# Fused macaron block on one core: tile 13's weighted values get the projections' bank, and VectorE's order in the last batch changes

## The chip, the core and the metric

The kernel runs on one core of a Trainium2 chip. The metric is the device time of one execution in microseconds (us), the median of several runs. Four engines matter: TensorE (PE), VectorE (DVE), ScalarE (ACT) and GpSimd (POOL). SyncE (SP) issues the DMAs. Each engine works through its own instructions in program order and meets the others only at semaphores.

## What is computed

A macaron block: half a feed-forward, attention, half a feed-forward, each on a layer-normed input and added to x. Both factors of every product of the feed-forward are first rounded to FP4 in blocks of 16.

```python
def fp4_quant_dequant(x):            # blocks of 16 along the last dim
    scale = jnp.maximum(jnp.max(jnp.abs(xb), axis=-1, keepdims=True) / 6.0, 1e-12)
    q = _GRID[jnp.searchsorted(_MID, jnp.abs(xb / scale))] * jnp.sign(xb) * scale
def fp4_linear(x, w): return einsum('bsk,nk->bsn', fp4_quant_dequant(x), fp4_quant_dequant(w))
def ffn(x):                          # H = 256, I = 704
    return fp4_linear(silu(fp4_linear(x, w_gate)) * fp4_linear(x, w_up), w_down)
def attn(x):                         # causal, one head of 256
    return softmax(mask((x Wq) (x Wk)^T / 16)) (x Wv)
x = x + 0.5 * ffn(layernorm(x))      # x: 4 x 2048 x 256, float32
x = x + attn(layernorm(x))
x = x + 0.5 * ffn(layernorm(x))
```

## The kernel before

x stays in SBUF for the whole kernel as 64 tiles of 128 rows, 16 to a batch (`TB = 16`, `NT = 64`, `B = 4`). Three phases follow each other: the first feed-forward (to about 404 us of the trace), attention (404 to 852), the second feed-forward. The feed-forwards go by pairs of tiles; q counts the pairs, and `NP = 32` is the first pair of the second one.

**Attention goes by slots.** All 16 slots of a batch stand in a row, and the order of each engine within a slot s is written out by hand in `pe_slot`, `dve_slot`, `act_slot` and `pool_slot`. In slot s:

- PE makes one projection product for a later group of four tiles (`pe_aux`, L1918 and L1925), the scores of tile s in up to four chunks of 512 keys (`pe_scores`, L1940), and the weighted values of tile s - 3 (`pe_pv`, L1952: 3(t + 1) products for tile t). In slots 0 and 2 of a batch the projection stands last.
- DVE turns the scores into a bias (`dve_softmax`: maxima L1445, mask L1443, L1448, L1450), takes the low half of the projection (`dve_aux_lo`, L1432) and adds the weighted values of tile s - 3 to x (`dve_attention_add`: L1457, L1459, L1463).
- ACT takes the projection's high half (`act_aux_hi`, L942) and the exponentials twice, as float16 (`act_p_hi`, L959) and as float32 (`act_exp`, L950).
- POOL subtracts the one from the other (`pool_p_lo`, L680). SP transposes both halves by DMA (`sp_p_T`, L516), which the weighted values three slots later read.

Slots 16, 17 and 18 of a batch are also slots 0, 1 and 2 of the next: the scores there belong to the next batch's first tiles, the weighted values to tiles 13, 14 and 15. The last batch has neither scores nor projections there; PE runs the first gate and up products of the second feed-forward in between (`pe_gate_up`, L1905).

**PSUM** has eight banks of 512 columns. Scores lie in banks 0 to 5 (`score_base` alternates 0 and 2 or 3), projections in bank 7 (`ps_a`) or 5 (`ps_b`), weighted values in bank 6, except those of tiles 0 and 2 (bank 2) and of the very last tile (bank 7); `out_bank` says which. Weighted values of one bank wait until DVE has added the tile that had it before (`added_before`, semaphore `o_add`). Two score tiles share banks, so `pe_scores` waits ahead of one chunk (`EXP_FIRST`) until the exponentials of the tile before are done (`p_exp`): chunk 3 of tile 12, chunk 0 of tile 13 (its chunks go 2, 3, 0, 1), chunk 2 of tile 14, chunk 0 of tile 15.

**The second feed-forward's first pairs are prepared in the last batch.** For pair NP + k, with `X_SLOT = (7, 9, 11, 13)`: mean and squares on ACT in slot X_SLOT[k]; z on ACT a slot later; in slot X_SLOT[k] + 2 DVE finds the block maxima and splits the scales (six instructions, L1096, L1109, L1113, L1124, L1128, L1132; called "the maxima" below) and POOL scales (`pool_x_y`, L634); in slot X_SLOT[k] + 3 ACT rounds (`act_x_n`, L824, right after the exponentials); in slot X_SLOT[k] + 4 (11 and 13, for pairs NP and NP + 1) DVE makes the codes and multiplies (L1136, L1140 and two of L1155; "the codes" below), and SP transposes them (`sp_x_T`, L437), behind the two transpositions of that slot's probabilities. The multiplication of NP + 1 reuses the buffer and waits for the landed transposition of NP. The first `dve_h` (L1166) of the second feed-forward waits for the last transposed probabilities, whose place it writes over, and the third gate and up product waits for it.

Of the kernel before, what the change touches and what calls it, by code (L numbers as in the profile page):

```python
# [5 lines left out]
def macaron_block_kernel(nc, x_in, wq_in, wk_in, wv_in, wg_in, wu_in, wd_in, out):  # L6
# [11 lines left out]
    B, T, D = x_in.shape  # L18
    F = wg_in.shape[0]
    NT = B * T // P  # L20
    TB = T // P
    NP = NT // 2
# [5 lines left out]
    GT = 4  # L28
    NG = TB // GT
# [33 lines left out]
    with ctx:  # L63
# [136 lines left out]
        ps = ctx.enter_context(nc.psum_tensor("ps", [P, 8, 512], f32))  # L200
# [4 lines left out]
        ps_m = ps[:, 7, :]  # L205
        ps_s = ps[:, 0:6, :].rearrange("p a c -> p (a c)")
        ps_o = [ps[:, k, 0:D] for k in (6, 2, 7)]
        ps_a, ps_b = ps[:, 7, :], ps[:, 5, :]
        ps_a0 = [ps[:, k, :] for k in (1, 2, 4, 5)]


# [73 lines left out]
        X_SLOT = (7, 9, 11, 13)  # L285
# [37 lines left out]
        def aux_first(s):  # L323

            return s % TB not in (0, 2)

        def scores_first(s):

            return s % TB in SCORES_FIRST

        def aux_bank(s):

            return ps_b if s % TB < 2 * GT and s % 2 else ps_a

        NCHUNK = chunks_before(TB)
# [17 lines left out]

        def out_bank(b, i):

            if b == B - 1 and i % TB == TB - 1:
                return 2
            return 1 if i % TB in (0, 2) else 0

# [23 lines left out]
        def next_slot(s):  # L383

            nxt = s % TB // GT + 1
            return (NS - 1, 0) if nxt == NG else (nxt, nxt % 2)
# [747 lines left out]
        def dve_x_c(q):  # L1134
            V.wait_ge(x_n, q + 1)
            V.tensor_scalar(xc, xn, 0.25 * CODE, 0.125 * CODE, ALU.mult, ALU.add).then_inc(x_c, 1)  # L1136

        def dve_x_g(q):
            V.wait_ge(x_c, q + 1)
            V.tensor_scalar(xc.bitcast(i16), xc.bitcast(i16), ROUND_CODE, ROUND_CODE, ALU.add, ALU.subtract  # L1140
                            ).then_inc(x_g, 1)

        def dve_x_q(q, pl, done=None):

            if pl == 0:
                V.wait_ge(x_g, q + 1)
                if x_alone(q):
                    V.wait_ge(x_sl, splits_alone(q))
                else:
                    V.wait_ge(h_sl, q - 2)  # L1150
                if done is not None:
                    V.wait_ge(x_T[done[1]], done[0] * 16 + 16)
            s = ((xsh, xsl)[pl] if x_alone(q) else jpl[:, pl * JW + 2 * HB:(pl + 1) * JW]
                 ).rearrange("p (t b) -> p t b", t=2)
            i = V.tensor_tensor(xq.rearrange("p (t l j b) -> p l t j b", t=2, l=2, j=BL)[:, pl],  # L1155
                                xc.rearrange("p (t j b) -> p t j b", t=2, j=BL),
                                s.unsqueeze(2).to_broadcast([P, 2, BL, XB]), ALU.mult)
            if pl == 1:
                i.then_inc(x_q, 1)
# [305 lines left out]
        def dve_slot(b, s, last=False):  # L1465
            g, q, t = b * NG + s // GT, b * TB + s, s - LAG

            def aux_lo_part():
                if has_next(s, last):
                    dve_aux_lo((g + 1) * GT + s % GT, s % GT, *next_slot(s), aux_bank(s))  # L1470

            def add_part():
                if t >= 0:
                    dve_attention_add(b, t, (b * TB + t) * D)

            if aux_first(s) and not scores_first(s):
                aux_lo_part()
            if has_scores(s, last):
                dve_softmax(q, s, b * NCHUNK + chunks_before(s))
            if not aux_first(s):  # L1480
                add_part()
            if not aux_first(s) or scores_first(s):
                aux_lo_part()
            if aux_first(s) and s <= 2 * GT:
                add_part()
            to_make, making = z_group(b, s + 1, last), z_group(b, s, last)
            if to_make is not None:
                dve_z_stats(to_make, to_make * (GT * D))
            if making is not None:
                dve_z(making, making * (GT * D))  # L1490

            for q in range(3):
                if last and s == X_SLOT[q] + 2:
                    dve_x_amax(NP + q)
                    dve_x_s(NP + q)
                    dve_x_rin(NP + q)
                    dve_x_sd(NP + q)
                    dve_x_sh(NP + q)
                    dve_x_sl(NP + q)
                if last and q < 2 and s == X_SLOT[q] + 4:  # L1500
                    dve_x_c(NP + q)
                    dve_x_g(NP + q)
                    dve_x_q(NP + q, 0, (NP // 2 - 1 + q, 1 - q))
                    dve_x_q(NP + q, 1)
            if aux_first(s) and s > 2 * GT:
                add_part()

        def dve_attention(dve):
            V.memset(wait_holder[:, 1:2], 0.0).then_inc(o_add, 1)
# [446 lines left out]
        def pe_slot(b, s, last=False):  # L1956
            g, q, t, i = b * NG + s // GT, b * TB + s, s - LAG, s % TB

            def aux():
                if has_next(s, last):  # L1960
                    a = (g + 1) * GT + s % GT
                    if s == 0:
                        nc.tensor.wait_ge(res, NT)
                    elif i == 1:
                        nc.tensor.wait_ge(p_exp, q - 1)
                        nc.tensor.wait_ge(aux_lo, a - 1)
                    elif 1 <= i <= 2 * GT:
                        nc.tensor.wait_ge(aux_lo, a - 1)
                    else:
                        nc.tensor.wait_ge(aux_lo, a)  # L1970
                    pe_aux(a, s % GT, next_slot(s)[0], aux_bank(s))

            def weighted_values():
                if t >= 0:
                    if added_before(b, t) >= 0:
                        nc.tensor.wait_ge(o_add, added_before(b, t) + 2)
                    if out_bank(b, t) == 2:
                        nc.tensor.wait_ge(aux_lo, B * NG * GT)
                    if t % GT == 0:
                        nc.tensor.wait_ge(aux_lo, (b * NG + t // GT + 1) * GT)  # L1980
                    if t == GT:
                        nc.tensor.wait_ge(keys_v, b * 16 + 16)
                    pe_pv(b, t)

            if aux_first(s):
                aux()
            if has_scores(s, last):
                if not isinstance(q, int) or q >= 2:
                    nc.tensor.wait_ge(p_exp, q - 1)
                if i % GT == 0:  # L1990
                    nc.tensor.wait_ge(aux_lo, g * GT + KT)
                if i == 2 * GT + 1:
                    nc.tensor.wait_ge(aux_lo, g * GT + GT)
                if i == GT:
                    nc.tensor.wait_ge(keys_z, (b + 1) * (16 * KT))
                pe_scores(i, q)
            weighted_values()
            if not aux_first(s):
                aux()
# [110 lines left out]
```

## Time and profile before

| | |
|---|---|
| time before, median of 3 runs | 1189.51 us (1189.47 to 1190.81) |
| the profiled execution's own time | 1191.1 us |
| its span | 1189.3 us |
| PE busy | 1153.1 us, 97% |
| DVE busy | 977.3 us, 82% |
| ACT busy | 791.0 us, 67% |
| POOL busy | 536.4 us, 45% |
| mean granted clock of TensorE | 0.997 |

Times in the rows are microseconds from the span's start. A timeline row is a run of like instructions of one engine: start, length, engine, line, form and count, and in brackets the idle time before it with what ended it. The length of a row of PE ends with the last product's drain: where two runs follow without a gap, the second starts 0.16 us before the first one's printed end.

### The profile page before, as it was taken

The numbers are of one execution on the slowest core, as the hardware profiler recorded it, in microseconds if no ns is written. First come the engines' busy times: TensorE is split into PE (matmuls) and PEld (weight loads), VectorE is DVE, ScalarE is ACT, GpSimd is POOL, SyncE is SP. The second block draws the span as 40 slices with busy tenths as digits, with TensorE's granted clock in tenths as the row PEclk, the third lists the DMA queues.
The fourth block names the chain that finished last, engine by engine and source line by source line (L and its number), as shares of the span: only waits on it lengthen the run. The fifth ranks groups of instructions, "written<-read, shape, count | busy, mean of one in ns | idle before, by whom it ended". The sixth has DMA issues, their size and how long they took to land.

```text
span 1189.3 us, 23657 instructions
## 1 busy us (share of the span) xinstructions
PE 1153.1 (97%) x7707; PEld 752.7 (63%) x7707; DVE 977.3 (82%) x2639; ACT 791.0 (67%) x1554; POOL 536.4 (45%) x532
## 2 busy tenths in 40 slices
PE   3799999999999999999999999999999999999998
PEld 2366666666666666776676667666666666666666
DVE  7999999999999775566548655763899999999996
ACT  7787888788775455344535443665688878888862
POOL 2355454454453154435444443454355555555531
PEclk9999999999999999999999999999999999999999
DMA  7555655664664465747565656556275556566565
GB/s 188 112 113 114 122 111 110 129 130 101 126 106 79 104 116 101 131 92 123 94 122 113 109 99 122 104 100 121 43 112 117 113 111 126 112 112 116 123 112 136
DMA packets 463275, 134.58 MB, mean 113 GB/s; under 512 B 441808, under 2 KB 462416, under 8 KB 463184
## 3 DMA queue, kind: packets, MB, share of 16 engines
q1 hardware_dynamic: 462096, 132.44, 58.6%
q10 hardware_dynamic: 1088, 1.05, 0.3%
q8 instruction: 42, 0.69, 0.2%
q14 instruction: 49, 0.40, 0.1%
HBM read 11.34 MB, written 8.39 MB: 17 GB/s over the span
## 4 chain that ended last, share of the span: by engine, by line
PE 61%; DVE 3%; issue 2%; ACT 1%; DMA 1%; POOL 0%; SPq 0%; DVEq 0%; ACTq 0%; POOLq 0%
PE ps L1905 19%; PE ps L1952 13%; PE ps L1940 13%; PE ps L1861 10%; PE ps L1918 3%; PE ps L1925 3%; DMA arena<-arena 1%; DVE arena L1445 1%; DVE arena L1432 0%; ACT arena L950 0%; PE ps L1852 0%; DVE arena L1236 0%; ACT arena L942 0%; DVE arena L1414 0%; DVE x_sb L1246 0%
## 5 line engine op out<-in xcount | busy, mean ns | idle before, releaser
L1905 PE MATMUL ps<-wguT,arena 128*128 128x512 f16 (+1 forms) x2304 | 479.5, 363 | 5.4 <-DMA arena<-arena 2.5
L1905 PEld LDWEIGHTS ps<-wguT,arena 128*128 128x128 f16 x2304 | 225.6, 98 | 226.5 <-DMA wguT<-arena 3.9
L645 POOL TENSOR_TENSOR arena<-arena 128x704 f32<-128x704 f32 x128 | 193.5, 1512 | 198.1 <-DVE arena L1179 197.6
L1861 PE MATMUL ps<-wdT,arena 128*128 128x256 f16 x2176 | 259.2, 274 | 4.6 <-DMA arena<-arena 4.3
L1861 PEld LDWEIGHTS ps<-wdT,arena 128*128 128x128 f16 x2176 | 213.1, 98 | 44.7 <-issue 4.3
L680 POOL TENSOR_TENSOR arena<-arena 128x128 f16<-128x128 f32 (+7 forms) x64 | 143.9, 2249 | 207.1 <-ACT arena L950 117.9
L959 ACT ACTIVATE arena<-ps,arena,cst 128x128 f16<-128x128 f32 (+7 forms) x64 | 80.5, 1258 | 171.4 <-DVE arena L1450 168.6
L1952 PE MATMUL ps<-arena 128*128 128x256 f16 x1632 | 188.7, 273 | 1.7 <-DVE x_sb L1463 1.6
L1940 PE MATMUL ps<-arena 128*128 128x512 f16 (+3 forms) x960 | 187.1, 347 | 1.1 <-ACT arena L950 1.1
L1952 PEld LDWEIGHTS ps<-arena 128*128 128x128 f16 x1632 | 158.8, 98 | 27.1 <-DVE x_sb L1463 3.1
L837 ACT ACTIVATE arena<-arena 128x704 int16<-128x704 f32 x128 | 100.3, 784 | 87.8 <-POOL arena L645 87.5
L830 ACT ACTIVATE arena<-ps,cst 128x704 f32<-128x704 f32 x128 | 107.6, 840 | 66.4 <-PE ps L1905 59.9
L1940 PEld LDWEIGHTS ps<-arena 128*128 128x128 f16 x960 | 91.0, 98 | 88.4 <-ACT arena L950 2.3
L1166 DVE SCALAR_TENSOR_TENSOR arena<-ps,cst,arena 128x704 f32<-128x704 f32 x128 | 117.2, 915 | 21.9 <-PE ps L1905 9.6
L1445 DVE TENSOR_REDUCE arena<-ps 128x1 f32<-128x512 f32 (+3 forms) x160 | 96.1, 608 | 23.8 <-PE ps L1940 21.6
L1236 DVE TENSOR_TENSOR arena<-arena 128x1408 f16<-128x1408 f16 x128 | 113.7, 889 | 0.2
L634 POOL TENSOR_TENSOR arena<-arena 128x512 f32<-128x512 f32 x64 | 69.0, 1078 | 98.0 <-DVE arena L1113 98.0
L1170 DVE TENSOR_REDUCE arena<-arena 128x44 f32<-128x704 f32 x128 | 112.1, 875 | 0.3
L843 ACT ACTIVATE arena<-arena 128x704 f16<-128x704 int16 x128 | 100.2, 783 | 2.4
L1432 DVE SCALAR_TENSOR_TENSOR arena<-ps,arena 128x512 f16<-128x512 f32 x64 | 43.8, 686 | 60.6 <-ACT arena L942 60.5
L950 ACT ACTIVATE arena<-ps,arena,cst 128x128 f32<-128x128 f32 (+7 forms) x64 | 80.0, 1251 | 9.7 <-POOL arena L680 9.7
L1463 DVE SCALAR_TENSOR_TENSOR x_sb<-ps,arena,x_sb 128x256 f32<-128x256 f32 x64 | 31.0, 484 | 61.3 <-PE ps L1952 59.7
(131 smaller groups left out, 1342.7 us busy)
## 6 DMA issues: line engine op xcount, KB each, us to landing
out_dram<-x_sb SPq DMA_DIRECT2D x32, 256.0 KB, 2.7
x_sb<-in_L_attn_x_dram SPq DMA_DIRECT2D x30, 256.0 KB, 3.4
arena<-arena SPq DMA_TRANSPOSE x384, 3.5
arena<-arena SPq DMA_DIRECT2D x8, 256.0 KB, 2.7
arena<-arena SPq DMA_DIRECT2D x4, 512.0 KB, 3.0
arena<-in_L_ffn_w_down_dram SPq DMA_DIRECT2D x1, 704.0 KB, 6.7
arena<-in_L_ffn_w_up_dram SPq DMA_DIRECT2D x1, 640.0 KB, 5.5
x_sb<-in_L_attn_x_dram ACTq DMA_DIRECT2D x2, 256.0 KB, 6.1
```

The costliest lines, as they stand in the source:

```text
L645: g.tensor_tensor(hy[u].rearrange("p (j b) -> p b j", j=BL), h[u].rearrange("p (b j) -> p b j", j=BL), hri[u].unsqueeze(2).to_broadcast([P ...
L680: nc.gpsimd.tensor_tensor(pq[k][1][:, 0:w], prob[:, 0:w], pq[k][0][:, 0:w], ALU.subtract).then_inc(p_lo, 1)
L830: nc.scalar.activation(sg[u], ps_gate[u], ACT.Silu, scale=cst[:, C_G:C_G + 1]).then_inc(h_silu, 1)
L837: nc.scalar.activation(hn[u], hy[u], ACT.Copy, scale=CELLS, bias=-0.5).then_inc(h_n, 1)
L1166: V.scalar_tensor_tensor(h[u], ps_up[u], cst[:, C_U:C_U + 1], sg[u], ALU.mult, ALU.mult).then_inc(h_h, 1)
L1170: V.tensor_reduce(ham[u], h[u].rearrange("p (b j) -> p b j", j=BL), axis=AX.X, op=ALU.max, apply_absolute_value=True).then_inc(h_amax, 1)
L1236: V.tensor_tensor(hq[u].rearrange("p (l j b) -> p l j b", l=2, j=BL), hc[u].rearrange("p (j b) -> p j b", j=BL).unsqueeze(1).to_broadcast( ...
L1445: m = V.tensor_reduce(scmax[:, c:c + 1], ps_s[:, c0 + c * GW:c0 + end], axis=AX.X, op=ALU.max)
L1861: i = nc.tensor.matmul(ps_dn[w % 2], hT[w][:, c * P:(c + 1) * P], wdT[:, k, :], start=(s == 0), stop=(s == len(DOWN_STEPS) - 1))
L1905: i = nc.tensor.matmul(psf[:, 1536 * u + lo:1536 * u + hi], xv[:, u, xl, kt, :], wguT[:, wl, lo // P:hi // P, kt, :], start=(s == 0), stop ...
L1940: m = nc.tensor.matmul(ps_s[:, c0:c0 + w], y[:, k, yl, qc:qc + P], zT[:, k, zl, k0:k0 + w], start=(s == 0), stop=(s == KT * 3 - 1))
L1952: m = nc.tensor.matmul(ps_o[out_bank(b, i)], pT[color(i)][pl][:, k, :], vs[:, vt, vl, :], start=(s == 0), stop=(s == len(steps) - 1))
```

## The change

Two edits. First, the weighted values of tile 13 of every batch go to bank 7 in place of bank 6. In slot 16 they then need no addition of tile 12; they wait for the projections of slot 15 to have left bank 7. The projection product of slot 16 goes to bank 4 (`ps_c`) and waits for the exponentials of tile 15, whose scores had that bank; the projection of slot 18 waits for the addition of tile 13. In the last batch tile 15 now waits for tile 13's addition. Second, in the last batch DVE makes the codes at the head of slots 11 and 13 and no longer behind the softmax, and in slots 9, 11 and 13 its addition precedes the maxima.

```diff
--- before.py
+++ after.py
@@ -205,7 +205,7 @@
         ps_m = ps[:, 7, :]
         ps_s = ps[:, 0:6, :].rearrange("p a c -> p (a c)")
         ps_o = [ps[:, k, 0:D] for k in (6, 2, 7)]
-        ps_a, ps_b = ps[:, 7, :], ps[:, 5, :]
+        ps_a, ps_b, ps_c = ps[:, 7, :], ps[:, 5, :], ps[:, 4, :]
         ps_a0 = [ps[:, k, :] for k in (1, 2, 4, 5)]
 
 
@@ -330,6 +330,8 @@
 
         def aux_bank(s):
 
+            if s == TB:
+                return ps_c
             return ps_b if s % TB < 2 * GT and s % 2 else ps_a
 
         NCHUNK = chunks_before(TB)
@@ -353,7 +355,7 @@
 
         def out_bank(b, i):
 
-            if b == B - 1 and i % TB == TB - 1:
+            if i % TB == TB - 3 or (b == B - 1 and i % TB == TB - 1):
                 return 2
             return 1 if i % TB in (0, 2) else 0
 
@@ -1473,6 +1475,12 @@
                 if t >= 0:
                     dve_attention_add(b, t, (b * TB + t) * D)
 
+            for k in range(2):
+                if last and s == X_SLOT[k] + 4:
+                    dve_x_c(NP + k)
+                    dve_x_g(NP + k)
+                    dve_x_q(NP + k, 0, (NP // 2 - 1 + k, 1 - k))
+                    dve_x_q(NP + k, 1)
             if aux_first(s) and not scores_first(s):
                 aux_lo_part()
             if has_scores(s, last):
@@ -1489,6 +1497,8 @@
             if making is not None:
                 dve_z(making, making * (GT * D))
 
+            if aux_first(s) and s > 2 * GT:
+                add_part()
             for q in range(3):
                 if last and s == X_SLOT[q] + 2:
                     dve_x_amax(NP + q)
@@ -1497,13 +1507,6 @@
                     dve_x_sd(NP + q)
                     dve_x_sh(NP + q)
                     dve_x_sl(NP + q)
-                if last and q < 2 and s == X_SLOT[q] + 4:
-                    dve_x_c(NP + q)
-                    dve_x_g(NP + q)
-                    dve_x_q(NP + q, 0, (NP // 2 - 1 + q, 1 - q))
-                    dve_x_q(NP + q, 1)
-            if aux_first(s) and s > 2 * GT:
-                add_part()
 
         def dve_attention(dve):
             V.memset(wait_holder[:, 1:2], 0.0).then_inc(o_add, 1)
@@ -1968,6 +1971,10 @@
                         nc.tensor.wait_ge(aux_lo, a - 1)
                     else:
                         nc.tensor.wait_ge(aux_lo, a)
+                    if s == TB:
+                        nc.tensor.wait_ge(p_exp, q)
+                    if s == TB + 2:
+                        nc.tensor.wait_ge(o_add, b * TB + TB - 1)
                     pe_aux(a, s % GT, next_slot(s)[0], aux_bank(s))
 
             def weighted_values():
@@ -1975,7 +1982,7 @@
                     if added_before(b, t) >= 0:
                         nc.tensor.wait_ge(o_add, added_before(b, t) + 2)
                     if out_bank(b, t) == 2:
-                        nc.tensor.wait_ge(aux_lo, B * NG * GT)
+                        nc.tensor.wait_ge(aux_lo, min((g + 1) * GT, B * NG * GT))
                     if t % GT == 0:
                         nc.tensor.wait_ge(aux_lo, (b * NG + t // GT + 1) * GT)
                     if t == GT:
```

PE's queue in slot 16 of the first batch, before: the scores of the next batch's tile 0, the weighted values of tile 13, the projection.

```order
L1940 MATMUL ps<-arena 128x128 [waits aux_lo,exp_done]
L1940 MATMUL ps<-arena 128x128 x5
L1952 MATMUL ps<-arena 128x256 [waits prob_hi_landed_1,attention_added]
L1952 MATMUL ps<-arena 128x256 x27
L1952 MATMUL ps<-arena 128x256 [waits prob_lo_landed_1]
L1952 MATMUL ps<-arena 128x256 x13
L1918 MATMUL ps<-arena,m_sb 128x512 [waits z_T_landed,aux_lo]
L1918 MATMUL ps<-arena,m_sb 128x512 x5
```

And after:

```order
L1943 MATMUL ps<-arena 128x128 [waits aux_lo,exp_done]
L1943 MATMUL ps<-arena 128x128 x5
L1955 MATMUL ps<-arena 128x256 [waits prob_hi_landed_1,aux_lo]
L1955 MATMUL ps<-arena 128x256 x27
L1955 MATMUL ps<-arena 128x256 [waits prob_lo_landed_1]
L1955 MATMUL ps<-arena 128x256 x13
L1921 MATMUL ps<-arena,m_sb 128x512 [waits z_T_landed,exp_done,aux_lo]
L1921 MATMUL ps<-arena,m_sb 128x512 x5
```

Nothing has moved; the weighted values have lost the wait `attention_added`, and the projection has gained `exp_done`.

DVE's queue in slot 11 of the last batch, before, from the low half of the projection on (the softmax's last row is L1450; the addition of tile 8 follows behind the maxima, L1096 to L1132):

```order
L1432 SCALAR_TENSOR_TENSOR arena<-ps,arena 128x2x256 [waits aux_hi]
L1445 TENSOR_REDUCE arena<-ps 128x1 [waits scores] x2
L1443 TENSOR_TENSOR ps<-ps,mask 128x128 [waits scores]
L1445 TENSOR_REDUCE arena<-ps 128x1 [waits scores_masked]
L1448 TENSOR_REDUCE arena<-arena 128x1 [waits chunk_max]
L1450 TENSOR_SCALAR arena<-arena,cst 128x1 [waits scores_max]
L1136 TENSOR_SCALAR arena<-arena 128x512 [waits x_cells]
L1140 TENSOR_SCALAR arena<-arena 128x512 [waits x_codes]
L1155 TENSOR_TENSOR arena<-arena 128x2x256 [waits x_T1_landed,x_slo,x_g]
L1155 TENSOR_TENSOR arena<-arena 128x2x256
L1096 TENSOR_REDUCE arena<-arena 128x32 [waits x_z]
```

And after:

```order
L1138 TENSOR_SCALAR arena<-arena 128x512 [waits x_cells]
L1142 TENSOR_SCALAR arena<-arena 128x512 [waits x_codes]
L1157 TENSOR_TENSOR arena<-arena 128x2x256 [waits x_T1_landed,x_slo,x_g]
L1157 TENSOR_TENSOR arena<-arena 128x2x256
L1434 SCALAR_TENSOR_TENSOR arena<-ps,arena 128x2x256 [waits aux_hi]
L1447 TENSOR_REDUCE arena<-ps 128x1 [waits scores] x2
L1445 TENSOR_TENSOR ps<-ps,mask 128x128 [waits scores]
L1447 TENSOR_REDUCE arena<-ps 128x1 [waits scores_masked]
L1450 TENSOR_REDUCE arena<-arena 128x1 [waits chunk_max]
L1452 TENSOR_SCALAR arena<-arena,cst 128x1 [waits scores_max]
L1459 RECIPROCAL arena<-arena 128x1 [waits exp_done]
```

The four instructions of the codes now stand ahead of the projection's low half and of the softmax of tile 11, and the addition (L1459) follows the softmax at once. Slot 13 moves in the same way, without a projection; there the first multiplication waits for `x_T0_landed`, the transposition of pair NP.

## Rows read from the trace of the kernel before

**Rows 1.** The page: busy time and share of the span by engine.

```profile
PE 1153.1 (97%) x7707; PEld 752.7 (63%) x7707; DVE 977.3 (82%) x2639; ACT 791.0 (67%) x1554; POOL 536.4 (45%) x532
```

**Rows 2.** PE's waits in total: microseconds, times, longest.

```profile
PE ps L1952 <- DVE x_sb L1463: 1.6, 4, 0.6
```

**Rows 3.** Timeline of slot 16, first batch: PE, then DVE and ACT.

```profile
494.99 0.50 PE L1940 MATMUL ps<-arena 128*128 128x128 f16 x6
495.81 4.76 PE L1952 MATMUL ps<-arena 128*128 128x256 f16 x42 [0.33 <-DVE x_sb L1463]
...
495.27 0.48 DVE L1463 SCALAR_TENSOR_TENSOR x_sb<-ps,arena,x_sb 128x256 f32<-128x256 f32 x1 [1.18 <-PE ps L1952]
...
496.00 0.20 ACT L950 ACTIVATION_READ_ACCUMULATOR arena<-ps,arena,cst 128x1 f32 x1
```

**Rows 4.** Timeline of PE, last batch, slots 12 to 14, then slot 16.

```profile
786.80 4.58 PE L1940 MATMUL ps<-arena 128*128 128x512 f16 x24
791.46 3.45 PE L1952 MATMUL ps<-arena 128*128 128x256 f16 x30
794.75 2.11 PE L1940 MATMUL ps<-arena 128*128 128x512 f16 x12
797.72 2.76 PE L1940 MATMUL ps<-arena 128*128 128x512 f16 x12 [0.86 <-ACT arena L950]
...
803.92 5.02 PE L1940 MATMUL ps<-arena 128*128 128x512 f16 x24
...
822.96 4.76 PE L1952 MATMUL ps<-arena 128*128 128x256 f16 x42 [0.65 <-DVE x_sb L1463]
```

**Rows 5.** Timeline of DVE, last batch, slot 11 into slot 12.

```profile
784.28 0.69 DVE L1432 SCALAR_TENSOR_TENSOR arena<-ps,arena 128x512 f16<-128x512 f32 x1 [4.24 <-ACT arena L942]
...
787.46 0.28 DVE L1136 TENSOR_SCALAR arena<-arena 128x512 f16<-128x512 int16 x1
...
788.78 0.68 DVE L1096 TENSOR_REDUCE arena<-arena 128x32 f32<-128x512 f32 x1
...
791.32 1.88 DVE L1445 TENSOR_REDUCE arena<-ps 128x1 f32<-128x512 f32 x3
```

**Rows 6.** Timeline of ACT, last batch, slots 10 to 13.

```profile
782.16 0.62 ACT L824 ACTIVATE arena<-arena 128x512 int16<-128x512 f32 x1
...
790.62 0.20 ACT L950 ACTIVATION_READ_ACCUMULATOR arena<-ps,arena,cst 128x1 f32 x1
...
797.47 0.20 ACT L950 ACTIVATION_READ_ACCUMULATOR arena<-ps,arena,cst 128x1 f32 x1
...
801.69 1.85 ACT L959 ACTIVATE arena<-ps,arena,cst 128x1792 f16<-128x1792 f32 x1 [2.53 <-DVE arena L1450]
...
805.17 0.20 ACT L950 ACTIVATION_READ_ACCUMULATOR arena<-ps,arena,cst 128x1 f32 x1
```

**Rows 7.** Timeline of POOL, last batch, slots 10 and 12.

```profile
782.40 2.87 POOL L680 TENSOR_TENSOR arena<-arena 128x1408 f16<-128x1408 f32 x1 [3.79 <-ACT arena L950]
...
797.80 3.35 POOL L680 TENSOR_TENSOR arena<-arena 128x1664 f16<-128x1664 f32 x1 [1.53 <-DMA arena<-arena]
```

**Rows 8.** Timeline: four of L1414 beside POOL, and four alone.

```profile
411.98 2.25 DVE L1414 TENSOR_SCALAR arena<-x_sb,arena 128x256 f32<-128x256 f32 x4
...
412.93 1.15 POOL L680 TENSOR_TENSOR arena<-arena 128x512 f16<-128x512 f32 x1 [2.00 <-ACT arena L959]
...
503.14 1.37 DVE L1414 TENSOR_SCALAR arena<-x_sb,arena 128x256 f32<-128x256 f32 x4
```

**Rows 9.** SP's transposition of pair NP, issue to landing, us min/median/max.

```profile
795.58 1.60 SPq L437 DMA_TRANSPOSE arena<-arena  x1
...
DMA to landing us min/median/max: 3.6/3.6/3.6
```

**Rows 10.** Timeline of PE and DVE where the second feed-forward begins.

```profile
827.56 10.97 PE L1905 MATMUL ps<-wguT,arena 128*128 128x512 f16 x54
...
833.71 0.95 DVE L1166 SCALAR_TENSOR_TENSOR arena<-ps,cst,arena 128x704 f32<-128x704 f32 x1 [5.40 <-DMA arena<-arena]
```

## The prediction

> **What bounds the kernel now.** I read the page first: PE is busy for 1153.1 us, 97% of the span [rows 1]. So a change pays only where PE stands still. PE's waits in total say that its weighted values waited 1.6 us for DVE's additions, in 4 places [rows 2]. Each wait costs some 0.16 us more than its printed idle time, the drain that otherwise overlaps the next run. The timelines place them, with one more for ACT:
>
> - In slot 16 of the first batch the weighted values of tile 13 start at 495.81; the scores before them end at 494.99 + 0.50 - 0.16 = 495.33, so 0.48 us are lost, to the addition of tile 12 that runs from 495.27 [rows 3]. Batches 2 and 3 show the same.
> - In the last batch the same wait loses 0.81 us at 822.96. Slot 12 loses 0.24 at 791.46 (against 786.80 + 4.58 - 0.16) to the addition of tile 8, slot 13 loses 1.02 at 797.72 (against 794.75 + 2.11 - 0.16 = 796.70) to the exponentials of tile 12 [rows 4]. Those come late because DVE ran codes, maxima and addition from 787.46 to 791.32 before it began the softmax of tile 12 [rows 5].
>
> **Bank 7 for tile 13.** Batches 1 to 3: the wait of 0.48 us goes. What is late next? The projections of slot 15 left bank 7 a slot earlier. The projection of slot 16 would start at 499.92 and needs the exponentials of tile 15, done at 496.20 [rows 3], 3.7 us of room. The wait of slot 18 on the addition of tile 13 has a whole slot. Gain 3 x 0.48 = **1.44 us**. In the last batch the 0.81 us buys nothing: the third gate and up product, at 827.56 + 2 x 3.57 = 834.70, already starts on the heels of DVE's first h, done at 833.71 + 0.95 = 834.66 [rows 10]. That h waits for the transposed probabilities of tile 15, a chain that begins at the scores of tile 15, before slot 16. I take 0.
>
> **The new order in slot 11.** Taken by instruction counts it is a gift: the codes (1.32 us, 787.46 to 788.78) move into the 4.24 us in which DVE waited for the projection's high half [rows 5]; the softmax of tile 12 starts 1.32 us sooner. But the codes start only when ACT's rounding is done, 782.16 + 0.62 = 782.78, and that stands right behind the exponentials of tile 10; and so does POOL's subtraction, which runs from 782.40 to 785.27 [rows 6, 7]. Does DVE run beside it? The nearest rows are four L1414, also a TENSOR_SCALAR from SBUF to SBUF: 1.37 us alone, 2.25 us where POOL's L680 began 0.01 us before the last of them; that one (issued at 412.94) ended at 414.23, 0.15 us after POOL's 414.08 [rows 8]. It was held until POOL had finished. The Trainium skill says the same (SBUF — State Buffer, section Who interferes with whom): a VectorE instruction in a two-port mode and a GpSimd one exclude each other for the whole instruction, whoever comes first. The trace agrees by its 0.88 us. In the kernel before, the codes ran at 787.46 and 801.58, when POOL was idle; the change moves them under POOL's longest instructions.
>
> So the first code ends at 785.26 + 0.15 = 785.41, and DVE is through with the four at 786.45 instead of being free at 784.28: everything behind, projection and softmax of tile 11, is **2.17 us late**. On from there:
>
> - Exponentials of tile 11: done at 790.82 + 2.17 = 792.99 [rows 6]. Chunk 3 of tile 12's scores waits for them, at 793.04; before, it stood at 790.87. Its products take 0.35, so the weighted values of tile 9 start at 793.39, and the scores of tile 13 3.29 later at 796.68, chunk 0 at 798.63.
> - Softmax of tile 12: starts at 791.32 + 2.17 - 1.32 = 792.17, 0.85 late; exponentials done at 797.67 + 0.85 = 798.52. PE's chunk 0 just meets them. PE is 798.63 - 797.72 = **0.91 us late** here; the waits of 0.24 and 1.02 are gone, in vain.
>
> **Slot 13.** The same again, with tile 12's subtraction: POOL starts it 0.13 after the exponentials, at 798.65, and needs 3.35, to 802.00 [rows 7]. ACT's rounding ends near 799.1, so the codes are held; the first ends at 802.14, all four by 803.18. Softmax of tile 13, whose scores have long been there: 3.03 us when it waits for nothing (0.60 for each 512 columns, 0.34 for 256, 0.32 for the mask, 0.73 + 0.19 + 0.25 to the bias), so the exponentials start at 806.21 instead of 801.69 and are done at 805.36 + 4.52 = 809.88 [rows 6]. Chunk 2 of tile 14 stood at 803.92 + 12 x 0.216 = 806.51 and could now start at 807.41; it waits until 809.94. PE is **3.43 us late**, and so are the scores of tile 15 and the chain to the first h that sets the second feed-forward's start.
>
> **Sum**: + 3.43 - 1.44 = + 2.0 us. The span goes from 1189.3 to 1191.3. The profiled execution took 1191.1 us against a median of 1189.51; I carry the difference over: **1191.5 us**. Each step of the chain can be off by 0.1 to 0.2, the sum by 0.5.
>
> **Rivals.**
>
> - *A: POOL does not hold the codes.* For it speaks that L1414 is float32 and the codes are 2-byte, so no row shows this very pair. Then slot 11 gains 0.24 + 1.02 = 1.26. But slot 13 has a wait of its own: the multiplication of pair NP + 1 needs the transposition of pair NP, issued at 795.58 and landed 3.6 later, at 799.2 [rows 9]. The softmax of tile 13 starts at 800.0, its exponentials end 1.4 later, at 806.8, and chunk 2 of tile 14, now due at 805.25, loses 1.55. PE + 0.29, in all - 1.44 + 0.29 = - 1.1: 1188.4 us.
> - *B: as meant*, neither hold nor landing counts: - 1.44 - 1.26 = - 2.7, 1186.8 us. Against it speaks the 3.6 us of the row. By the Trainium skill's fixed cost of about 2.0 us for a DMA (DMA: Bandwidth & Descriptors, on its two cost components) the data would land at 797.6 and A would become B; the row, for this very transfer, decides.
> - *C: slower by more.* In slot 9 the maxima now stand behind the addition and end at 773.6, while POOL's subtraction for tile 9 begins at 773.8. If they slip by 0.2 us, POOL holds the last of them until 776.4, and the projection's low half, due at 776.08, is 0.4 late; the loop of ACT and DVE carries that to slot 11. + 2.4, 1191.9 us; with a second hold of the small DVE instructions behind POOL up to 1192.6.
> - *D: the banks are not free*: the bank change moves the wait instead of removing it. The 3.7 us above speak against it; + 3.4, 1192.9 us.
>
> **Chances.** Forecast 0.72, A 0.10, B 0.04, C 0.11, D 0.03. A measurement of this kernel tells about 0.2% (2.4 us) from no change, that is below 1187.1 or above 1191.9. Of the forecast's 0.72 I put 0.12 above that bound, since it lies only 0.4 away; of C 0.07; with D 0.22 slower. Faster is B alone, 0.04. Same 0.74. The forecast's own range is 1190.8 to 1192.2; with A and C the range runs from 1188.3 to 1192.6.
>
> **What would show it.** Right: in the last batch the first code's row (L1138 there) is far longer than 0.28 us and ends with POOL's subtraction, twice; PE waits for ACT ahead of 128-column scores of tile 12 (some 2.3 us) and in the scores of tile 14 (2.5 us); no wait of PE for DVE's addition is left in slot 16 of batches 1 to 3. Wrong: codes of 0.28 us at 782.8 (then A, if PE waits 1.5 us in tile 14, or B, if it does not), or a new wait ahead of the projection in slot 16 (D).

## The result, and the profile after

| | before | after |
|---|---|---|
| median | 1189.61 us (22 runs) | 1192.29 us (22 runs) |
| lowest to highest | 1189.4 to 1191.39 | 1190.74 to 1194.73 |
| the profiled execution | 1191.1 us, span 1189.3 | 1192.3 us, span 1190.5 |
| ratio after / before | | 1.0018, interval 1.0012 to 1.0024 |

The change makes the kernel slower by an amount at the edge of what can be told: the ratio stands for 2.1 us (1.4 to 2.9), the medians lie 2.7 apart, the two profiled executions 1.2. These differ because the runs fall into groups: before has 15 at 1189.4 to 1189.8 and 7 at 1190.8 to 1191.4, after has 9 at 1190.7 to 1191.4, 9 at 1192.3 to 1192.6 and 4 at 1193.5 to 1194.7. The medians of the first groups lie 1.4 us apart and those of the second 1.2; more runs of after lie in the higher groups, which makes up the rest. The traces have the difference between a kernel's first two groups ahead of attention; so I also count from PE's first wait in attention to the first down product of the second feed-forward. In the timelines of PE these two rows are, before:

```profile
407.61 1.47 PE L1918 MATMUL ps<-arena,m_sb 128*128 128x512 f16 x6 [0.48 <-DVE arena L1432]
...
856.10 2.02 PE L1861 MATMUL ps<-wdT,arena 128*128 128x256 f16 x17 [0.28 <-DMA arena<-arena]
```

and after (all lines have moved by 2 or 3):

```profile
407.69 1.47 PE L1921 MATMUL ps<-arena,m_sb 128*128 128x512 f16 x6 [0.47 <-DVE arena L1434]
...
857.33 2.02 PE L1864 MATMUL ps<-wdT,arena 128*128 128x256 f16 x17 [0.29 <-DMA arena<-arena]
```

That is 448.49 us before and 449.64 after: **+ 1.15 us** by this count, which holds one execution of each.

The page after, to be read against [rows 1]: PE does the same work, and DVE is busy for 4.5 us more, though it has the same 2639 instructions.

```profile
PE 1152.3 (97%) x7707; PEld 752.6 (63%) x7707; DVE 981.8 (82%) x2639; ACT 790.8 (66%) x1554; POOL 536.0 (45%) x532
```

Where DVE's 4.5 us are is seen in its timeline of slots 10 to 13 of the last batch, against [rows 5]:

```profile
781.40 2.59 DVE L1138 TENSOR_SCALAR arena<-arena 128x512 f16<-128x512 int16 x1 [2.78 <-ACT arena L826]
784.02 0.29 DVE L1142 TENSOR_SCALAR arena<-arena 128x512 int16<-128x512 int16 x1
784.35 0.76 DVE L1157 TENSOR_TENSOR arena<-arena 128x512 f16<-128x512 f16 x2
785.03 0.68 DVE L1434 SCALAR_TENSOR_TENSOR arena<-ps,arena 128x512 f16<-128x512 f32 x1
...
797.81 3.07 DVE L1138 TENSOR_SCALAR arena<-arena 128x512 f16<-128x512 int16 x1 [1.81 <-ACT arena L826]
```

and in POOL's, against [rows 7]:

```profile
780.98 2.86 POOL L682 TENSOR_TENSOR arena<-arena 128x1408 f16<-128x1408 f32 x1 [3.79 <-ACT arena L952]
...
797.39 3.34 POOL L682 TENSOR_TENSOR arena<-arena 128x1664 f16<-128x1664 f32 x1 [0.39 <-issue]
```

The first code took 0.28 us before; now it takes 2.59 and 3.07 us. It ends at 783.99 and 800.88, each time 0.15 us after POOL's subtraction (783.84, 800.73). The two excesses, 2.31 and 2.79, more than make up the page's 4.5 us. PE then waits twice for ACT's exponentials, and no longer for DVE's addition. Its timeline in slots 12 to 16 of the last batch, against [rows 4]:

```profile
791.61 0.51 PE L1943 MATMUL ps<-arena 128*128 128x128 f16 x6 [2.18 <-ACT arena L952]
791.96 3.44 PE L1955 MATMUL ps<-arena 128*128 128x256 f16 x30
795.23 4.84 PE L1943 MATMUL ps<-arena 128*128 128x512 f16 x24
...
808.66 2.44 PE L1943 MATMUL ps<-arena 128*128 128x512 f16 x12 [2.40 <-ACT arena L952]
...
814.87 5.34 PE L1943 MATMUL ps<-arena 128*128 128x512 f16 x24
820.05 9.01 PE L1955 MATMUL ps<-arena 128*128 128x256 f16 x81
828.89 10.86 PE L1908 MATMUL ps<-wguT,arena 128*128 128x512 f16 x54
```

The 81 products are tiles 12 and 13 in one run: the wait in slot 16 is gone. The same in the first batch, against [rows 3], where the projection (L1921) follows without a wait too:

```profile
495.06 0.50 PE L1943 MATMUL ps<-arena 128*128 128x128 f16 x6
495.40 4.75 PE L1955 MATMUL ps<-arena 128*128 128x256 f16 x42
499.99 0.38 PE L1921 MATMUL ps<-arena,m_sb 128*128 128x512 f16 x1
```

Scores of tile 15 stand at 814.87 in place of 812.71, 2.16 us late. At the second feed-forward's first down product only 1.15 are left. What comes between is POOL's last subtraction and the first `dve_h`. Before, the subtraction began at

```profile
823.49 4.07 POOL L680 TENSOR_TENSOR arena<-arena 128x2048 f16<-128x2048 f32 x1 [5.30 <-ACT arena L950]
```

and `dve_h` 6.15 us after its end, at 833.71 [rows 10]. After, POOL and then DVE:

```profile
825.65 4.07 POOL L682 TENSOR_TENSOR arena<-arena 128x2048 f16<-128x2048 f32 x1 [5.30 <-ACT arena L952]
...
834.91 0.95 DVE L1168 SCALAR_TENSOR_TENSOR arena<-ps,cst,arena 128x704 f32<-128x704 f32 x1 [5.26 <-DMA arena<-arena]
```

That is 5.19 us: the last transposed probabilities came 0.96 us sooner behind POOL. What set this is not known.

### The profile page after: what moved, and what is told of

Same layout as the page of the kernel before. It is cut to its first block, busy times and chain, and to the rows that moved or that the text cites. A ratio compares the mean times of both kernels' runs of the same rounds, so it can differ in the third digit from the quotient of the medians.

```text
span 1190.5 us, 23660 instructions
## 1 busy us (share of the span) xinstructions
PE 1152.3 (97%) x7707; PEld 752.6 (63%) x7707; DVE 981.8 (82%) x2639; ACT 790.8 (66%) x1554; POOL 536.0 (45%) x532
## 4 chain that ended last, share of the span: by engine, by line
PE 60%; DVE 4%; ACT 1%; issue 1%; DMA 1%; SPq 0%; DVEq 0%; ACTq 0%
PE ps L1908 19%; PE ps L1955 13%; PE ps L1943 12%; PE ps L1864 10%; PE ps L1921 3%; PE ps L1928 3%; DVE arena L1447 1%; DMA arena<-arena 1%; ACT arena L952 1%; DVE arena L1434 0%; DVE arena L1138 0%; PE ps L1855 0%; DVE ps L1445 0%; DVE arena L1238 0%; DVE arena L1452 0%
```

## The experiments

"By the trace" is the count from PE's first wait in attention to the first down product, less the 448.49 of before. The kernel before ran beside each group: 1189.75 us (26 runs) beside the first four experiments, 1189.87 (23) beside the next four, 1189.60 (21) beside the last three.

| version | median us (runs) | ratio to before, interval | by the trace |
|---|---|---|---|
| after | 1192.29 (22) | 1.0018 (1.0012 to 1.0024) | + 1.15 |
| banks alone | 1187.55 (11) | 0.9979 (0.9970 to 0.9988) | - 2.30 |
| DVE's order alone | 1193.24 (9) | 1.0024 (1.0014 to 1.0034) | + 3.56 |
| after, POOL waits for the codes | 1187.94 (11) | 0.9983 (0.9974 to 0.9992) | - 2.10 |
| the same, pair transposed first | 1186.32 (6) | 0.9968 (0.9956 to 0.9980) | - 3.57 |
| bank 7 in the last batch alone | 1189.21 (11) | 0.9993 (0.9984 to 1.0002) | - 0.56 |
| banks alone, gates wait | 1188.47 (11) | 0.9989 (0.9980 to 0.9998) | - 1.55 |
| after, only slot 11's codes moved | 1194.17 (7) | 1.0039 (1.0026 to 1.0051) | + 3.86 |
| after, only slot 13's codes moved | 1194.08 (5) | 1.0037 (1.0023 to 1.0051) | + 3.92 |
| banks and additions first | 1199.09 (5) | 1.0073 (1.0059 to 1.0087) | + 10.29 |
| banks and codes first | 1191.42 (11) | 1.0017 (1.0008 to 1.0026) | + 0.97 |
| banks in batches 1 to 3 alone | 1188.13 (11) | 0.9988 (0.9979 to 0.9997) | - 1.64 |

### The two edits apart

Banks alone: the change without its edits in `dve_slot`.

> The bank change alone, VectorE's order as before. Theory (VectorE's codes held behind GpSimd's subtraction cost the time): no hold here, so the time falls by 3 x 0.48 us, about 1.4 us below the kernel before, the first code's two rows stay at 0.28 us, and no wait of TensorE for an addition is left in slot 16 of the first three batches. In the last batch the 0.24 and 1.02 us in slots 12 and 13 stay. Rival (the new waits of the bank change, on the exponentials of tile 15 or on tile 13's addition, cost the time): at or above the kernel before, with a new gap ahead of the projections of slot 16 or 18.

DVE's order alone: the change without the edits of `aux_bank`, `out_bank` and PE's waits.

> VectorE's new order alone, banks as before. Theory: both codes held (2.6 and 3.1 us instead of 0.28), TensorE 3.4 us later at the scores of tile 15 than in the kernel before; of that some 2.5 to 3.4 us reach the end, since the last transposition of attention landed 1 us sooner after its issue in the changed kernel's trace than in the one before. Rival (the order is harmless, the banks cost): within 0.5 us of the kernel before or 1.3 us faster.

With the banks alone the codes take 0.28 us, the waits in slots 12 and 13 stay, and PE runs the weighted values of tiles 12 and 13 without a wait between them. The banks give 2.2 us by the medians, 0.8 more than expected; DVE's order costs 3.5. Their sum by the trace, - 2.30 + 3.56 = + 1.26, is the change's + 1.15. The timeline of PE with the order alone shows the two waits of after again, 2.18 and 2.40 us, though the banks are those of before:

```profile
791.67 0.51 PE L1941 MATMUL ps<-arena 128*128 128x128 f16 x6 [2.18 <-ACT arena L950]
...
808.73 2.44 PE L1941 MATMUL ps<-arena 128*128 128x512 f16 x12 [2.40 <-ACT arena L950]
```

### Is it POOL that holds the codes?

The changed kernel, with POOL's subtraction in slots 10 and 12 of the last batch behind the codes. DVE's program is untouched.

```diff
@@ pool_p_lo @@
+            if b == B - 1 and i + 1 in (X_SLOT[0] + 4, X_SLOT[1] + 4):
+                nc.gpsimd.wait_ge(x_q, NP + 1 + X_SLOT.index(i - 3))
```

> The changed kernel, but GpSimd's subtractions of tiles 10 and 12 in the last batch wait until VectorE has done the codes, so that nothing holds them; nothing else moves. Theory: the first code takes 0.28 us in slot 11 and TensorE's 2.3 us ahead of chunk 3 of tile 12 go; in slot 13 the codes' first multiplication waits for the transposition of pair NP, landed near 797.8, so TensorE still loses about 1.5 us in the scores of tile 14. Sum -1.1 us against the kernel before. Rival (the codes are late for another reason, or their place ahead of the softmax costs even without a hold): as the changed kernel, +1.2 us or more.

The timeline of DVE:

```profile
779.95 0.29 DVE L1140 TENSOR_SCALAR arena<-arena 128x512 f16<-128x512 int16 x1 [2.77 <-ACT arena L828]
...
794.21 0.29 DVE L1140 TENSOR_SCALAR arena<-arena 128x512 f16<-128x512 int16 x1 [1.81 <-ACT arena L828]
...
796.43 0.76 DVE L1159 TENSOR_TENSOR arena<-arena 128x512 f16<-128x512 f16 x2 [1.60 <-DMA arena<-arena]
```

Both codes are back at 0.29 us and PE's wait ahead of tile 12's last chunk is gone. So the hold is POOL's, and it is the whole price of slot 11. In slot 13 the multiplication now waits 1.60 us for the transposition of pair NP; PE's timeline has it in front of tile 14's chunk 2:

```profile
803.86 2.44 PE L1945 MATMUL ps<-arena 128*128 128x512 f16 x12 [1.19 <-ACT arena L954]
```

This is rival A's landing, whose place the hold had covered: 1.19 + 0.16 = 1.35 us lost where A had 1.55. The time came out 1.8 us under before, where 1.1 was expected.

The next kernel is the same with the transpositions of pairs NP and NP + 1 issued ahead of those of the probabilities of slots 11 and 13:

```diff
+                for n in range(2):
+                    if b == B - 1 and s == X_SLOT[n] + 4:
+                        sp_x_T(NP + n, n)
...
-                for n in range(2):
-                    if b == B - 1 and s == X_SLOT[n] + 4:
-                        sp_x_T(NP + n, n)
```

> As the run with GpSimd's waits, and SyncE issues the transpositions of pairs NP and NP + 1 ahead of those of tiles 11 and 13 and no longer behind them. Theory: the transposition of pair NP has landed long before slot 13, the codes there run at once, and TensorE's waits in the scores of tiles 12, 13 and 14 are all gone: 2.7 us below the kernel before. Rival (the landing is not what holds slot 13, or the earlier transposition delays those of the probabilities): no better than the run with GpSimd's waits, or a new wait of TensorE for transposed probabilities.

At 1186.32 us it is the fastest version, 3.4 us under before, where 2.7 was expected. The chunks of tile 14 are one run, and from slot 11 to slot 16 of the last batch PE waits for nothing:

```profile
799.92 5.02 PE L1945 MATMUL ps<-arena 128*128 128x512 f16 x24
```

This is rival B, reached by two more edits. In this kernel, in the one before it and in "banks alone" the gain is 0.7 to 0.8 us above what was expected; the next experiments look for that share.

### What the last batch's 0.81 us are worth

Bank 7 for tile 13 in the last batch alone, in the kernel before:

```diff
         def out_bank(b, i):
-            if b == B - 1 and i % TB == TB - 1:
+            if b == B - 1 and i % TB in (TB - 3, TB - 1):
                 return 2
```

> The kernel before, with tile 13's weighted values in bank 7 in the last batch alone (batches 1 to 3 and the order as before). It tells whether the 0.81 us that tile 13's weighted values wait there are worth anything. On record: nothing, because the third gate and up product waits for DVE's first h: 1189.6 us, with the wait gone and as much new idle time ahead of that product. Theory now: the start of that h has followed PE's first gate product by 5.7 to 5.9 us in all traces, so the 0.8 us is kept: 1188.8 us, first h and third product 0.8 us sooner, counted from the start of attention.

The complement, banks alone in batches 1 to 3:

```diff
-            if i % TB == TB - 3 or (b == B - 1 and i % TB == TB - 1):
+            if (b < B - 1 and i % TB == TB - 3) or (b == B - 1 and i % TB == TB - 1):
                 return 2
```

> The kernel before with tile 13's bank changed in batches 1 to 3 alone (banks of slots 16 and 18 as in the change). On record: 3 x 0.48 = 1.44 less, 1188.2 us; the other 0.66 of the bank change alone (2.1) were then the last batch's, as that part alone showed. If it gives the whole 2.1, 1187.5 us, the last batch's wait is worth nothing, as on record.

Batches 1 to 3 give 1189.60 - 1188.13 = 1.47 us, the forecast's 1.44. The last batch alone gives 1189.87 - 1189.21 = 0.66, 0.56 by the trace; its ratio's interval just includes none, so by itself it tells nothing. But banks alone, with both, has 2.20, that is 0.7 more than batches 1 to 3, and by the trace - 2.30 against - 1.64. Together they say that the last batch is worth some 0.6 us, not 0. In the trace of the last batch alone the third gate and up product does wait for the first h, as the forecast had it,

```profile
834.09 3.73 PE L1905 MATMUL ps<-wguT,arena 128*128 128x512 f16 x18 [0.23 <-DVE arena L1166]
```

but that h stands 5.60 us behind POOL's last subtraction, not 6.15.

What makes this stretch shorter? In the first six traces h started 6.02 to 6.18 us behind PE's first gate product, and the transposed probabilities landed 0.27 us before h (the 5.7 to 5.9 us in the expectation above are the landing, not h's start). So I made that product later in "banks alone":

```diff
         def pe_gate_up(gp, qd, par, u, k):
+            if k == 0 and gp >= NP:
+                nc.tensor.wait_ge(o_add, NT - 1)
```

> The bank change alone, and PE's first gate and up product of slot 16 waits in addition for the addition of tile 13 (about 0.85 us; nothing is left out). It tells what sets the landing of the last transposed probabilities. If it follows PE's gate product: landing 5.8 us behind it, so 5.9 us behind POOL's last subtraction in place of 5.1. If it follows POOL's subtraction and something else made it short: still 5.1 us behind POOL. The time is 1188.4 us by both (0.85 above the bank change alone, since PE's own products then set the start of the third); the landing decides.

The time came out as both theories had it. The stretch from POOL's end did not: h stands 5.63 us behind POOL's end and 5.55 behind the first gate product. The expectation speaks of the landing; with the 0.27 us added, theory one wanted some 6.1 us behind the gate product and 6.2 behind POOL's end, theory two 5.34 from POOL's end, the value of banks alone. Neither holds. Over all traces the stretch is 6.15 before and 6.13 with the order alone, 5.60 to 5.63 in three others, 4.84 to 5.43 in the rest. One of the three is that with the banks of batches 1 to 3 alone (5.62), where PE's waits in the last batch are those of before. What decides it stays open.

### The order taken apart

The first two put one slot's codes back behind the softmax, where they were, and leave all else of the change.

> The changed kernel with the codes of slot 13 put back behind the softmax: only slot 11's codes stand at the head. Theory (each hold by POOL costs by itself): 2.34 us of waiting ahead of tile 12's chunk in place of 0.24 + 1.02, so + 1.1; banks - 2.3; in all - 1.2, 1188.4 us. The codes of slot 13 take 0.28 us. Rival: the first hold delays the loop of ACT and DVE for good, so that tile 14's scores wait in any case: 1190 us or more.

> The changed kernel with the codes of slot 11 put back behind the softmax: only slot 13's codes stand at the head. Theory: the hold of slot 13 alone costs 2.6 us ahead of tile 14's chunk 2; banks - 2.3; in all + 0.3, 1189.9 us; the sum of this run's change and of the one with slot 11 alone, banks counted once, is that of the changed kernel. Rival: the second hold was only there because the first had shifted DVE against POOL: then the first code takes 0.28 us and the time is near that of the bank change alone, 1187.6 us.

Both are slower than the whole change, by some 2 us, and both theories fell. (The first one's rival has the time, over 1190 us, but not the place: tile 14's scores run without a wait, and it is tile 15's that wait.) With slot 13's codes alone at the head, slot 11 has the order softmax, addition, codes, maxima. The timelines of DVE and POOL there:

```profile
785.29 0.28 DVE L1138 TENSOR_SCALAR arena<-arena 128x512 f16<-128x512 int16 x1
...
787.81 0.13 DVE L1126 SCALAR_TENSOR_TENSOR arena<-arena 128x32 f32<-128x32 f32 x1
787.98 3.12 DVE L1130 SCALAR_TENSOR_TENSOR arena<-arena 128x32 f16<-128x32 f32 x1
791.12 0.98 DVE L1134 TENSOR_TENSOR arena<-arena 128x32 f16<-128x32 f32 x1
```

```profile
787.94 3.10 POOL L682 TENSOR_TENSOR arena<-arena 128x1536 f16<-128x1536 f32 x1 [5.69 <-issue]
791.00 1.06 POOL L636 TENSOR_TENSOR arena<-arena 128x512 f32<-128x512 f32 x1
```

L1130 works on 32 columns and takes 0.19 us where POOL rests. It began 0.04 after POOL's subtraction and took 3.12; L1134, behind it, was held by POOL's next. In the kernel before, the maxima ended 0.4 us ahead of POOL (790.37 + 0.19 against 790.95); the addition put ahead of them takes 0.8 (790.48 to 791.32), and the room is gone. This is rival C's mechanism, two slots later than C had it. In the other kernel it is the multiplication of slot 13 that runs into tile 13's subtraction (at 804.20). There the addition, now ahead of the codes, first waited 2.23 us for PE's weighted values:

```profile
802.91 0.48 DVE L1465 SCALAR_TENSOR_TENSOR x_sb<-ps,arena,x_sb 128x256 f32<-128x256 f32 x1 [2.23 <-PE ps L1960]
...
803.95 4.16 DVE L1157 TENSOR_TENSOR arena<-arena 128x512 f16<-128x512 f16 x2
```

By the Trainium skill (SBUF — State Buffer, section Who interferes with whom) a VectorE instruction with two inputs in SBUF contends with a GpSimd one that reads SBUF, besides those in a two-port mode. L1130 (3.12 for 0.19) and L1157 (4.16 for 0.76) agree.

And there is a second price. PE waited 4.82 us in the one, ahead of the second half of tile 13's scores, and 3.39 in the other, ahead of the second half of tile 15's, and then ran slower. PE's timeline with slot 13's codes alone, twelve products that took 2.76 us in [rows 4], the same with slot 11's codes alone, and the first one's table by stretch (columns: stretch, its length, busy time of PE, PEld, DVE, ACT and POOL with counts, granted clock, DMA share, GB/s):

```profile
798.42 5.30 PE L1948 MATMUL ps<-arena 128*128 128x512 f16 x12 [4.82 <-ACT arena L952]
```

```profile
817.56 4.28 PE L1948 MATMUL ps<-arena 128*128 128x512 f16 x12 [3.39 <-ACT arena L952]
```

```profile
790.00:800.00 10.00, 5.18 (x32) 3.00 (x30) 6.58 (x13) 4.96 (x6) 4.61 (x6) 0.84 0.58 108
800.00:810.00 10.00, 10.00 (x55) 5.71 (x54) 8.49 (x21) 3.95 (x5) 1.99 (x2) 0.81 0.33 61
810.00:820.00 10.00, 10.00 (x67) 6.45 (x66) 5.25 (x13) 5.49 (x11) 7.84 (x6) 1.00 0.80 121
```

The sum of it: wait 4.98 in place of 0.24 + 1.02, products + 2.54, banks - 2.3: + 4.0, measured + 3.92 by the trace. With slot 11's codes alone the waits are 2.34 and 3.56: 2.34 + 3.56 - 1.26, products + 1.52 (4.28 for 2.76), banks - 2.3: + 3.9, measured + 3.86.

The last two leave both slots' codes at one place and move the additions alone, or the codes alone:

> The changed kernel with the codes of both slots put back behind the softmax: banks, and the additions ahead of the maxima. Expected by the two runs before: with the addition ahead, codes and maxima stand later against POOL, so in slot 11 the sixth or fifth instruction of the maxima is held for some 3 us (as with slot 13's codes alone) and PE waits 5.0 ahead of tile 13's first chunk in place of 0.24 + 1.02: + 3.7. Slot 13 may be held once more. In all 1191.2 us (slot 11 alone) to 1194.7 (both), 1194 if I have to name one. If the additions' place were harmless and only the codes' cost anything: 1187.6 us, as the bank change alone.

> The changed kernel with the additions put back behind the maxima in slots 9, 11 and 13: banks, and the codes at the head. If the holds of the two first codes are the whole price: the same as the changed kernel, 1190.9 to 1192.3 us, waits of 2.2 and 2.4 us of PE for the exponentials. If the additions' place has a price of its own: less by that.

Additions first, codes behind the softmax, is the worst version, 9.5 us over before: both holds of the two kernels above and both slow stretches, 4.97 + 3.54 - 1.26 + 2 x 2.54 - 2.3 = + 10.0 against + 10.29. The 1194.7 us expected at the most had the holds and left out the slow products, 5.1 us. Here one multiplication of DVE began 0.01 us before POOL, and POOL's subtraction took 3.86 us in place of 3.59; the second multiplication then waited for it, as before:

```profile
809.34 4.15 DVE L1157 TENSOR_TENSOR arena<-arena 128x512 f16<-128x512 f16 x2
...
809.35 3.86 POOL L682 TENSOR_TENSOR arena<-arena 128x1792 f16<-128x1792 f32 x1 [6.90 <-issue]
```

So in the change the codes at the head do good as well as harm: they take 1.3 us out from between the addition and the maxima, and the maxima get through before POOL starts.

Codes first, additions behind, is the change's equal within what can be told. Its waits are not the change's, though. The first, as long as in after, was followed by 30 slow products, the second is short:

```profile
790.04 0.51 PE L1943 MATMUL ps<-arena 128*128 128x128 f16 x6 [2.19 <-ACT arena L952]
790.39 5.10 PE L1955 MATMUL ps<-arena 128*128 128x256 f16 x30
...
806.91 2.44 PE L1943 MATMUL ps<-arena 128*128 128x512 f16 x12 [0.69 <-ACT arena L952]
```

2.35 + (5.10 - 3.44) + 0.85 = 4.86; in after the two waits make 2.34 + 2.56 = 4.90. PE's slower run only filled the wait that came behind it. The additions' place has no price of its own here.

## Why the prediction was right, and where it was not

**The outcome.** No change that can be told was the likeliest, with the change slower by 2.0 us. By the ratio it is 2.1. The median of 1192.29 is 0.8 over the 1191.5 forecast: 0.1 above the forecast's own range, which ends at 1192.2, and inside the whole range, which ends at 1192.6. That 2.0 and 2.1 agree so closely is in part luck. Like groups of runs lie 1.2 to 1.4 us apart, the trace has + 1.15, and a step that missed makes up the difference.

**The hold** was right, in kind and in size. It rested on one row: a row of a float32 instruction, 0.15 us after POOL's end, carried over to a 2-byte one. With the 1.44 us taken off that the banks had given PE by then, the first code was due to end at 783.97 and 800.70; it ended at 783.99 and 800.88. PE's waits were due to end at 791.60 and 808.50; they ended at 791.61 and 808.66. Letting POOL wait brought the codes back to 0.29 us. So engines do not meet only at semaphores, as the description of the kernel has it: DVE and POOL also hold each other up. The forecast's + 3.43 for the order measured + 3.5.

**Banks in batches 1 to 3** were right: 1.44 forecast, 1.47 measured.

**The step that failed** is "in the last batch the 0.81 us buys nothing". It buys 0.6. The reasoning took the first h as fixed by the chain from tile 15's scores, at 6.15 us behind POOL's last subtraction, as one trace had it, and let the third gate product wait for it. That the two lay 0.04 us apart was read as h being the bound. But the same stretch is 4.84 to 5.63 us in eleven of the twelve other traces, and 6.13 only with the order alone. With 6.15 the 0.81 is worth nothing, with 5.60 it gave 0.56 to 0.66. Counted in, the change would have been forecast at + 1.4 us: near the + 1.15 of the trace and the 1.2 to 1.4 between like groups, and less than the ratio says. Why the stretch differs from trace to trace stays open.

**The rivals.** A's landing was real: it came up as soon as the hold was gone, at 1.35 us, and its transposition again took 3.6 us from issue to landing. B's time, 1186.8, was reached and passed (1186.3) by a kernel that removes both. C did not happen in slot 9, by a hair: the maxima end at 772.21 and POOL starts at 772.36.

```profile
772.02 0.19 DVE L1134 TENSOR_TENSOR arena<-arena 128x32 f16<-128x32 f32 x1
...
772.36 2.62 POOL L682 TENSOR_TENSOR arena<-arena 128x1280 f16<-128x1280 f32 x1 [4.97 <-issue]
```

Its mechanism, an addition put ahead that pushes other DVE work under POOL's subtraction, decided three of the versions above, with PE's wait in slot 13 added in two of them. D did not happen: the projection in slot 16 follows without a wait.

**Not foreseen** were PE's slow products after a wait. In the profiled execution of after they did not occur, but the same wait had them in another kernel. That runs of after reach to 1194.73, when before's end at 1191.39, would fit slow products in some executions: the four runs from 1193.5 us up have a mean granted clock of 0.993 or 0.994, where most others have 0.997 (two others have 0.994 as well). But no trace of such a run of after was taken, so this is not shown.

## What to carry to other kernels

Before moving a VectorE instruction, lay its new time against GpSimd's timeline: a forward move of 1.3 us of DVE work into idle time cost some 3.4 us, because two long GpSimd instructions stood there, and putting the addition, 0.8 us and in one slot a wait of over 2 us for PE, ahead of other DVE work, with that move left out, cost more still. What decided in these traces is which engine's instruction started first, so a wait on GpSimd, or the order of two DMAs, can be worth more than the move itself. Where two things end within 0.1 us of each other, take the shift of either as worth something: a gain is nothing only if the other one's time is known over several executions.

## What the runs showed of the hardware that I had not expected

- A DVE instruction of 32 columns (0.19 us) took 3.12 us when it began 0.04 us after a GpSimd subtraction. Its own small size did not spare it: it was held until POOL's end, like the 512-column codes.
- PE's granted clock fell after a wait of 4.82 us and of 3.39 us: twelve products took 5.30 and 4.28 us in place of 2.76. In the former all of them ran at the lower of the two levels (1.2 GHz): 12 x 512 columns in the 5.14 us without the drain are 1.2 per ns. After waits of 2.40 and 2.18 us in after it stayed at 1.00, after one of 2.19 in "banks and codes first" it fell (0.83 over 790 to 800 us; 5.10 for 3.44). The tables by stretch, of "banks and codes first" and of after:

```profile
790.00:800.00 10.00, 9.96 (x62) 6.55 (x63) 6.51 (x13) 6.83 (x14) 8.51 (x6) 0.83 0.77 142
```

```profile
790.00:800.00 10.00, 8.39 (x61) 5.65 (x62) 6.52 (x16) 8.39 (x16) 7.77 (x6) 1.00 0.66 122
```

- From the end of POOL's last subtraction to the start of the h that waits for its transposition, 4.84 to 6.15 us passed in the thirteen traces. The cause stayed open.
